# Score products of even and odd heads alternated on TensorE, with a new order of stages on every engine

**Trace summary.** One profiled execution on the slowest core, in us unless ns is written; L12 is line 12 of the kernel. 1 busy time (PEld: TensorE's weight loads), 2 busy tenths in 40 slices (PEclk: granted clock), 3 DMA queues, 4 the chain that ended last, 5 costly groups with the idle time before them and its releaser, 6 DMA issues.

```text
span 1893.5 us, 56758 instructions
## 1 busy us (share of the span) xinstructions
PE 1718.3 (91%) x21700; PEld 1008.3 (53%) x21700; DVE 1434.1 (76%) x2549; ACT 1106.9 (58%) x1675; POOL 1132.4 (60%) x931
## 2 busy tenths in 40 slices
PE   4689999999999999999999999999999999999975
PEld 3245555555555555555555555555555555555543
DVE  5577886877878778878878787878888777778642
ACT  1365665656656656657656566566566565565531
POOL 5476665656666666666666666667567565656520
PEclk8699998999999999999999999999999999999887
DMA  3012111112211111221111211112121111211111
GB/s 108 6 30 49 45 45 27 39 27 57 56 49 33 34 39 45 66 49 28 39 38 45 59 49 36 28 39 52 52 57 37 29 40 38 50 27 39 35 26 31
DMA packets 72291, 79.49 MB, mean 42 GB/s; under 512 B 16254, under 2 KB 41980, under 8 KB 72060
## 3 DMA queue, kind: packets, MB, share of 16 engines
q1 hardware_dynamic: 72060, 75.91, 16.3%
HBM read 18.18 MB, written 1.05 MB: 10 GB/s over the span
## 4 chain that ended last, share of the span: by engine, by line
PE 63%; DVE 11%; SPq 9%; issue 8%; DMA 5%; ACT 2%; POOL 1%; DVEq 1%; POOLq 0%; ACTq 0%
PE px L554 15%; PE po L602 15%; SPq L337 9%; PE pm L634 8%; PE ps L586 6%; PE px L568 5%; PE px L574 4%; DMA pT<-pd 4%; PE pm L676 3%; PE pm L668 3%; DVE pd L796 2%; DVE t L847 2%; PE pm L659 2%; PE ps L582 1%; ACT sq L426 1%
## 5 line engine op out<-in xcount | busy, mean ns | idle before, releaser
L996 POOL TENSOR_TENSOR t<-t 128x1024 f32<-128x1024 f32 x192 | 453.2, 2360 | 20.2 <-DVE t L847 20.2
L554 PE MATMUL px<-wqkv,xstage 128*128 (+1 forms) x768 | 437.9, 654 | 22.2 <-DVE t L847 15.7
L832 DVE TENSOR_TENSOR t<-px,tab 128x512 f32<-128x512 f32 x384 | 263.8, 687 | 239.7 <-ACT sq L426 214.0
L1024 POOL TENSOR_TENSOR ex<-ex,rsum 128x1024 f32<-128x1024 f32 x96 | 182.6, 1903 | 388.0 <-DVE rsum L858 388.0
L1003 POOL TENSOR_TENSOR qkr<-t,rn 128x1024 f32<-128x1024 f32 x192 | 361.0, 1901 | 85.7 <-PE px L568 79.9
L426 ACT ACTIVATE sq<-px 128x512 f32<-128x512 f32 x384 | 226.6, 591 | 144.7 <-PE px L554 141.7
L847 DVE TENSOR_TENSOR t<-px,tab 128x512 f32<-128x512 f32 x384 | 261.2, 680 | 0.0
L586 PEld LDWEIGHTS ps<-kT,qT 64*32 64x32 f32 x12288 | 179.7, 107 | 113.3 <-issue 113.3
L568 PEld LDWEIGHTS px<-ident,qkr 128*128 128x128 f32 x1536 | 177.5, 142 | 109.9 <-issue 71.2
L602 PEld LDWEIGHTS po<-pT,vb 128*64 128x64 f32 x3072 | 189.9, 151 | 77.6 <-issue 77.2
L568 PE MATMUL px<-ident,qkr 128*128 128x128 f32 x1536 | 224.4, 279 | 7.5 <-DVE t L847 6.2
(11 more groups left out here) (124 smaller groups left out, 2144.7 us busy)
## 6 DMA issues: line engine op xcount, KB each, us to landing
pT<-pd SPq DMA_DIRECT2D x672, 64.0 KB, 2.0
wqkv<-in_L_ffn_Wqkv_dram SPq DMA_DIRECT2D x36, 256.0 KB, 3.0
xstage<-xst SPq DMA_DIRECT2D x96, 64.0 KB, 1.9
pE<-pd SPq DMA_DIRECT2D x96, 64.0 KB, 2.0
wo<-in_L_ffn_Wo_dram SPq DMA_DIRECT2D x6, 512.0 KB, 4.2
w<-in_L_ffn_W_dram SPq DMA_DIRECT2D x6, 341.0 KB, 3.5
x<-in_x_dram SPq DMA_DIRECT2D x4, 256.0 KB, 3.8
out_dram<-x SPq DMA_DIRECT2D x4, 256.0 KB, 2.6
```

Source lines behind the costliest of these rows:

```text
L554: pe.matmul(X[c % 2][:, :], xstage[:, p.u, :], w, start=True, stop=True).then_inc(qk_done, 1)
L832: dve.tensor_tensor(t1[:, r.u % 2, cs].rearrange("p (h d) -> p h d", d=DH), src, tb[:, c // 2, :].unsqueeze(1).to_broadcast([P, HP, DH]), ...
L996: pool.tensor_tensor(t1[:, n.u % 2, ks], t1[:, n.u % 2, ks], t2[:, ks], ALU.add)\
```

**Timings so far.**

- time, median of 3 runs (range): 1906.18 us (1902.84 to 1915.95)
- profiled execution: time / span: 1895.3 / 1893.5 us
- busy: PE matmul / weight load: 1718.3 us (91%) / 1008.3 us (53%)
- busy: DVE / ACT / POOL: 76% / 58% / 60%
- chain that ended last, by engine: PE 63%, DVE 11%, SyncE queue 9%, issue 8%, DMA 5%
- mean granted TensorE clock: 0.956 of full speed

**Reference program.**

```python
q, k, v = split(shift_tokens(x) @ Wqkv, 3)       # 16 heads of 64
q, k = rotary(l2norm(q) * q_scale), rotary(l2norm(k) * k_scale)
sim = einsum('bhwie,bhwje->bhwij', q, [k_before, k_own]) * 8.0     # 32 x 64
attn = softmax(where(mask, -max, sim), -1)
x = (attn @ [v_before, v_own]).reshape(b, n, 1024) @ Wo + x
x = ffn(shift_tokens(x)) + x     # layer norm, W1, a * gelu(gate), W2
```

**Change tried.**

`score` is called once per tile, not once per bank. It writes the mask into both banks first and then alternates, product by product, between the even head (rows 0 to 63 of the array, bank `S[0]`) and the odd head (rows 64 to 127, bank `S[1]`). The number and shapes of the products are the same. The lists of stages on TensorE, ScalarE, VectorE and GpSimd are also put in a new order, with new lags. Outside the diff below, the pipeline runs one more step at the end (`LAST` 15) and the loads of `wo` and `w2` are issued one step later.

```diff
@@ -468,24 +468,24 @@
                         wait(act, weighed, n.back(3), 4, 4)
                     act.copy(vb[:, n.u, c * 512:(c + 1) * 512], X[c][:, :]).then_inc(v_copied, 1)
 
-                do(at, 5, exps)
-                do(at, 1, square, 1)
-                do(at, 2, take_root)
-                do(at, 1, square, 2)
-                do_row(at, 11, gelu, 0)
-                do(at, 6, copy_weighed, 0)
                 do(at, 1, square, 3)
-                do(at, 6, copy_weighed, 1)
+                do(at, 4, exps)
                 do(at, 3, copy_turned, 0)
-                do_row(at, 11, gelu, 1)
                 do(at, 3, copy_turned, 1)
                 do(at, 3, copy_turned, 2)
+                do(at, 3, copy_turned, 3)
+                do_row(at, 11, gelu, 1)
+                do(at, 3, copy_v, 0)
+                do(at, 5, copy_weighed, 0)
+                do(at, 3, copy_v, 1)
+                do(at, 5, copy_weighed, 1)
+                do(at, 1, take_root)
+                do(at, 0, square, 0)
                 do_row(at, 10, scale_xn)
-                do(at, 3, copy_turned, 3)
-                do(at, 3, copy_v, 0)
-                do(at, 3, copy_v, 1)
+                do(at, 0, square, 1)
                 do_row(at, 11, gelu, 2)
-                do(at, 0, square, 0)
+                do_row(at, 10, gelu, 0)
+                do(at, 0, square, 2)
 
             run(act, step)
 
@@ -573,22 +573,24 @@
                     w = wqkv[:, bass.ds(layer(n) % 2, 1), 2 * INNER + c * 512:2 * INNER + (c + 1) * 512].squeeze(1)
                     pe.matmul(X[c][:, :], xstage[:, n.u, :], w, start=True, stop=True).then_inc(v_done, 1)
 
-                def score(t, q):
+                def score(t):
+
 
                     tp = t.u % 2
-                    if q == 0:
-                        wait(pe, turned_copied, t, 4, 4)
-                    wait(pe, less_max, t.back(1), 2, q + 1)
-                    pe.matmul(S[q][:, :], identb[:, :], maskb[:, 0 if t.u == 0 else 1, :, :],
-                              start=True, stop=False, skip_group_check=True)
+                    wait(pe, turned_copied, t, 4, 4)
+                    for q in range(2):
+                        wait(pe, less_max, t.back(1), 2, q + 1)
+                        pe.matmul(S[q][:, :], identb[:, :], maskb[:, 0 if t.u == 0 else 1, :, :],
+                                  start=True, stop=False, skip_group_check=True)
                     for h in range(HP):
                         for w in range(QW):
-                            last = pe.matmul(S[q][w * WIN:(w + 1) * WIN, h * 2 * WIN:(h + 1) * 2 * WIN],
-                                             qT[64 * q:64 * q + 64, tp, h, w * WIN:(w + 1) * WIN],
-                                             kT[64 * q:64 * q + 64, h, t.u * P + w * WIN:t.u * P + (w + 2) * WIN],
-                                             start=False, stop=True, skip_group_check=True)
-                    last.then_inc(scored, 1)
-
+                            for q in range(2):
+                                last = pe.matmul(S[q][w * WIN:(w + 1) * WIN, h * 2 * WIN:(h + 1) * 2 * WIN],
+                                                 qT[64 * q:64 * q + 64, tp, h, w * WIN:(w + 1) * WIN],
+                                                 kT[64 * q:64 * q + 64, h, t.u * P + w * WIN:t.u * P + (w + 2) * WIN],
+                                                 start=False, stop=True, skip_group_check=True)
+                                if h == HP - 1 and w == QW - 1:
+                                    last.then_inc(scored, 1)
 
                 def weigh_half(v, i, hq, first, edge):
                     par, hp = i % 2, 4 * (i // 2) + hq
@@ -677,35 +679,34 @@
                     if c == NF - 1:
                         last.then_inc(w2_done, 1)
 
+                do_row(at, 12, ffn_in, 2)
+                do_row(at, 9, out_proj, 0)
+                do(at, 5, weigh_edge)
+                do(at, 1, project_qk, 2)
+                do(at, 1, project_qk, 3)
+                do_row(at, 12, ffn_out, 0)
+                do_row(at, 9, out_proj, 1)
+                do_row(at, 11, ffn_in, 0)
+                do(at, 5, weigh)
+                do(at, 3, turn, 0)
+                do_row(at, 9, out_proj, 2)
+                do_row(at, 9, out_proj, 3)
+                do(at, 3, turn, 1)
                 do_row(at, 12, ffn_out, 1)
-                do_row(at, 9, out_proj, 1)
+                do_row(at, 11, ffn_gate, 1)
+                do(at, 3, turn, 2)
+                do(at, 3, turn, 3)
+                do_row(at, 11, ffn_in, 1)
+                do_row(at, 9, turn_back)
+                do_row(at, 12, ffn_out, 2)
+                do(at, 3, project_v, 0)
+                do(at, 3, project_v, 1)
+                do(at, 3, score)
+                do(at, 0, project_qk, 0)
                 do_row(at, 10, turn_xn)
-                do(at, 3, turn, 3)
-                do(at, 3, project_v, 0)
-                do_row(at, 12, ffn_out, 2)
+                do(at, 0, project_qk, 1)
                 do_row(at, 11, ffn_gate, 2)
-                do_row(at, 9, out_proj, 2)
                 do_row(at, 10, ffn_gate, 0)
-                do_row(at, 9, out_proj, 3)
-                do(at, 3, project_v, 1)
-                do(at, 0, project_qk, 0)
-                do_row(at, 9, turn_back)
-                do(at, 3, score, 0)
-                do(at, 0, project_qk, 1)
-                do(at, 5, weigh_edge)
-                do(at, 0, project_qk, 2)
-                do(at, 5, weigh)
-                do(at, 0, project_qk, 3)
-                do(at, 3, score, 1)
-                do_row(at, 10, ffn_in, 0)
-                do(at, 2, turn, 0)
-                do_row(at, 11, ffn_out, 0)
-                do_row(at, 11, ffn_in, 2)
-                do_row(at, 10, ffn_gate, 1)
-                do_row(at, 8, out_proj, 0)
-                do(at, 2, turn, 1)
-                do(at, 2, turn, 2)
-                do_row(at, 10, ffn_in, 1)
 
             run(pe, step)
 
@@ -911,46 +912,46 @@
                                              b2p[ch, bass.ds(layer(e), 1)], fT[ch, k:k + N], ALU.add, ALU.add)\
                         .then_inc(xst_set, 1)
 
+                do_row(at, 11, gate_u, 0)
+                do_row(at, 12, gate_u, 2)
+                do_row(at, 10, norm, 0)
+                do(at, 4, sum_exp)
+                do(at, 4, invert_sum)
+                do_row(at, 10, norm, 1)
+                do(at, 1, sum_squares, 0)
+                do(at, 1, sum_squares, 1)
+                do_row(at, 9, add_y1, 0)
                 do_row(at, 9, add_y1, 1)
-                do(at, 1, sum_squares, 1)
+                do(at, 1, floor_squares)
                 do_row(at, 9, stats, 0)
+                do(at, 4, turn_p, 0)
                 do_row(at, 9, stats, 1)
-                do(at, 0, rope_cos, 0)
+                do(at, 4, turn_p, 1)
                 do_row(at, 9, stats, 2)
-                do(at, 0, rope_sin, 0)
+                do_row(at, 10, norm, 2)
+                do_row(at, 11, gate_u, 1)
+                do_row(at, 12, add_y2, 0)
+                do_row(at, 10, norm, 3)
                 do_row(at, 9, stats, 3)
                 do_row(at, 9, mean_var, 0)
                 do_row(at, 9, mean_var, 1)
                 do_row(at, 9, mean_var, 2)
                 do_row(at, 9, mean_var, 3)
-                do(at, 1, floor_squares)
-                do_row(at, 12, add_y2, 0)
+                do_row(at, 9, add_eps)
+                do(at, 3, row_max, 0)
+                do(at, 3, subtract_max, 0)
+                do_row(at, 12, add_y2, 1)
+                do(at, 1, invert_root)
+                do(at, 0, rope_cos, 0)
+                do(at, 0, rope_sin, 0)
                 do(at, 0, rope_cos, 1)
-                do_row(at, 9, add_eps)
                 do(at, 0, rope_sin, 1)
-                do(at, 4, sum_exp)
+                do(at, 3, row_max, 1)
+                do(at, 3, subtract_max, 1)
                 do(at, 0, rope_cos, 2)
                 do(at, 0, rope_sin, 2)
-                do(at, 4, invert_sum)
-                do_row(at, 9, norm, 0)
                 do(at, 0, rope_cos, 3)
                 do(at, 0, rope_sin, 3)
-                do_row(at, 10, gate_u, 0)
-                do_row(at, 9, norm, 1)
-                do_row(at, 9, norm, 2)
-                do_row(at, 11, gate_u, 2)
-                do_row(at, 9, norm, 3)
-                do_row(at, 12, add_y2, 1)
-                do(at, 4, turn_p, 0)
-                do(at, 1, invert_root)
-                do(at, 4, turn_p, 1)
-                do(at, 0, sum_squares, 0)
-                do(at, 3, row_max, 0)
-                do(at, 3, subtract_max, 0)
-                do(at, 3, row_max, 1)
-                do(at, 3, subtract_max, 1)
-                do_row(at, 8, add_y1, 0)
-                do_row(at, 10, gate_u, 1)
 
             run(dve, step)
 
@@ -1031,13 +1032,13 @@
```

(18 more changed lines are left out.)

**Predicted.** The prediction took TensorE's matmul side, busy for 91% of the span, to bound the kernel. From 1906 us it took 30 for the score products and 50 for the order of stages: about 1826 us, between 1765 and 1905.

**After the run.** Run time went up by 14.3%.

The changed kernel takes 2182.63 us (median of 4 runs, 2176.97 to 2190.50), against 1909.60 us for the kernel before in the same comparison: a ratio of 1.143, 95% interval 1.138 to 1.149. It is 14% slower, and the prediction lay far off.

A forecast was written before the change was run, and what follows sets the result against it.

The forecast's parts named there:

- The step that failed: TensorE's waits for the probabilities' DMAs and ahead of the last feed-forward product: half of 101 us won by new lists, 50 us.
- The feed-forward wait: TensorE idle 35.8 us ahead of the last feed-forward product; counted in the 101 us of which half would be won.
- what was reckoned: Score products on TensorE, alternated between row halves: a group shrinks by 0.1 to 0.2 us, 30 us as the likely case.
- The other half of the step: TensorE's matmul side, 91% busy: what it does faster, or no longer waits for, comes off the end nearly whole.
- The slower way that the prediction named: VectorE's first maximum, a group later, delays about half the tiles, 50 us: 1956 us; slower by over 1% had 0.14.

**Why the prediction was wrong.**

The prediction was 1826 us, within 1765 to 1905 us; the changed kernel took 2182.63 us.

**The step that failed is the one on the order of the stages.** It counted 101 us of waits of TensorE, for the DMAs of the probabilities and ahead of a feed-forward product, and took half of them as won, because the new lists turn the probabilities earlier within VectorE's step. It read a place in one engine's list, and never followed what that place depends on through the other engines' lists. The wait for the DMAs went from 65.4 to 239.9 us. The main cause of the loss is a closed circle of program orders: TensorE takes the edge products of one tile, which need the DMAs, ahead of two k projections; the squares of these projections stand ahead of the next tile's exponentials on ScalarE, their ropes ahead of its sums on VectorE, their sum ahead of its probabilities on GpSimd; and from these come the turning and the eight DMAs that the next edge products wait for. The kernel before has such a circle too, but a shorter one, without the exponentials and the sums: the reciprocal of the sums starts 4.8 us after the edge products there and 9.5 us after them in the change (medians). From the edge products of one tile to those of the next it takes 20.7 or 22.8 us (medians of the first and second interval in a row pass), where the kernel before took 17.1 and 18.6 us. With the edge products moved behind the two projections, and nothing else changed, the kernel took 1897.68 us and the wait was 53.8 us: one line holds the whole loss of 285 us. The feed-forward wait, the other part of the 101 us, only moved to another product (35.8 us before, 36.9 us after).

**The lower clock is part of it, and was not in the prediction.** Behind most of these waits TensorE runs at a granted clock near 0.50 (1.2 GHz), and the work there lies in the circle. The projections' busy time grew from 437.9 to 507.4 us and that of the edge products from 86.5 to 116.3 us, 99.3 us together. From the start of the edge products to the end of the two projections the trace has 5.12 us on average (69 rounds), and 3.03 us in the one round where both ran at 1.00. 2.09 us for 72 rounds would be 150 us, about half of the loss; that is an estimate, no run shows it. The fall of the clock is in its turn bound to the waits: with the edge products behind the projections the mean was 0.99, against 0.90.

**The score products gained twice what was reckoned, and the gain was worth nothing.** The prediction held that weight loads come one behind the other, so that a group shrinks by 0.1 to 0.2 us, and took 30 us as the likely case (192 groups make that 19 to 38 us, not 20 to 30). The busy time fell by 60.1 us. About half of it is not from alternating: with the new order and two separate groups back to back the products took 182.0 us, 28.8 us less than before, and a pair of groups 1.89 us, near twice the 0.94 us that the prediction read for the loads of one. Alternating saved 31.3 us more, which the limit by loads one behind the other does not allow: the trace has 128 alternated weight loads in 1.32 us, where 64 in one row half took 0.94 us. The Trainium skill, "TensorEngine Tiling (Array Packing)", section "Tiling Modes" (key properties), says that different tiles can load weights and multiply in parallel; this trace agrees.

The other half of the step, that what TensorE does faster comes off the end nearly whole, was wrong: with the new order and two separate groups the kernel took 2177.92 us, no different from the change. With the circle opened, by the edge products behind the two projections, it was 1877.72 us with separate groups and 1897.68 us with alternated ones, and with both groups early in the old order 1934.15 and 1985.20 us. TensorE's busy share of 91% did not mean that its work set the pace. The Trainium skill, "Perfetto Trace Analysis", section "Identifying the Most-Contended Engine", calls matmul busy time a poor measure of how close a kernel is to its roofline, because pipelined instructions look smaller in the trace. These pairs do not test that reason; they show another one, that the neighbours of a busy engine can set the pace.

**The slower way that the prediction named was a different one.** It priced a first maximum that comes a group later at 1956 us. That link is likely: with the circle open, VectorE waited 131.9 us for alternated scores and 76.7 us for separate ones, and the time differs by 20 us. It is not what cost 285 us, since undoing the alternation in the changed kernel gave nothing back.

**What stays open.** Why alternating costs 51 us in the old order when both groups stand early was not taken apart. VectorE hardly waited for the scores there, 0.7 us or less in both traces, so what was seen with the circle open does not explain it. What did differ was TensorE's wait for the DMAs, 80.3 us alternated and 51.1 us separate (this one in its slowest execution, 1953.86 us). Nor was it tried how much of the loss the clock alone would give back.

**What to carry to other kernels.**

In a pipeline of engines with fixed lists, a place in a list is judged by following a tile round all engines: if a product that waits for a DMA stands ahead of work that the next such DMA depends on, the length of that circle, 20.7 or 22.8 us here by the medians, is the least time for such a tile, whatever the engines' busy shares. The wait can also lower the clock of the work behind it, and so lengthen the circle. Before a busy engine's work is shortened, look whether its neighbours would only wait at another place: here the 30 us or so that alternating took off TensorE brought nothing or a loss at all three places. When two results are consumed one after the other, it may be better to finish the first one early than both together, as the 20 us with the circle open suggest.

**What was not expected of the hardware.**

Products of 64 rows by 32 columns in one row half, 64 instructions (32 products) at a time between other work, are busy for about 1.10 us a group; two such groups back to back take 1.89 us, and alternated between the two row halves 1.49 us, so the second row half is far from free. A pair of projection instructions takes 0.86 us among others of its kind and about 1.05 us between tiled products, by the distances of their starts in the chain of the kernel before:

```profile
1030.12 0.86 PE px L554 x2
...
1032.22 1.05 PE px L554 x2
1033.28 1.05 PE po L602 x32
```
